# Expert weight loads issued by ScalarE instead of the sync queue

**Trace summary.** How to read it: one execution, slowest core, us unless ns; L and a number is a source line. 1 busy time by engine, 2 the same in 40 slices (tenths; PEclk the granted TensorE clock), 3 DMA queues, 4 the chain that set the end, 5 groups by cost and what they waited for, 6 DMA issues and landing times. The chain is left out here.

```text
span 749.1 us, 15380 instructions
## 1 busy us (share of the span) xinstructions
PE 620.5 (83%) x4518; PEld 519.7 (69%) x4519; DVE 408.0 (54%) x1174; ACT 304.4 (41%) x959; POOL 303.2 (40%) x422
## 2 busy tenths in 40 slices
PE   0844999599699989898998964379999999999991
PEld 0743867376477666676775654369999999999991
DVE  0352567247574857657486353325555555555551
ACT  1302256236344536345453431035555444444550
POOL 5012114205652847647364666403334333333332
PEclk9985699759675969669596685599999999999997
DMA  9322247637645776737666462212222223323321
GB/s 258 141 84 60 53 124 144 151 78 136 177 114 102 195 145 174 144 87 202 115 181 116 140 117 70 74 38 44 42 42 42 42 43 43 45 43 44 46 23 16
DMA packets 82057, 73.73 MB, mean 98 GB/s; under 512 B 17114, under 2 KB 74034, under 8 KB 81954
## 3 DMA queue, kind: packets, MB, share of 16 engines
q1 hardware_dynamic: 54072, 52.52, 26.1%
q0 software_dynamic: 26560, 19.80, 18.6%
q10 hardware_dynamic: 1376, 0.82, 0.5%
HBM read 45.42 MB, written 16.55 MB: 83 GB/s over the span
## 5 line engine op out<-in xcount | busy, mean ns | idle before, releaser
L838 ACT ACTIVATE probs<-pT 89x356 f32<-89x356 f32 x192 | 88.5, 463 | 180.0 <-PE pT L576 179.7
L1436 POOL DMA_INDIRECT out_rows<-work,gate_row x52 | 90.4, 1739 | 168.4 <-DMA out_rows<-work,gate_row 82.6
L1117 DVE TENSOR_REDUCE mx<-pS 89x2 f32<-89x356 f32 x192 | 96.4, 521 | 82.5 <-PE pS L562 80.1
L741 PE MATMUL pV<-experts,vboth 128*128 x624 | 111.7, 328 | 0.9 <-DVE work L1278 0.9
L562 PE MATMUL pS<-kdiag,qpack 96*89 96x356 f32 x192 | 81.0, 427 | 29.6 <-DMA kdiag<-qk_lo 20.9
L741 PEld LDWEIGHTS pV<-experts,vboth 128*128 128x128 f32 x624 | 101.0, 191 | 2.2 <-issue 1.2
L1270 DVE TENSOR_TENSOR vboth<-stage_s 128x384 f32<-128x384 f32 x104 | 58.1, 558 | 56.6 <-ACT stage_s L928 56.6
L576 PE MATMUL pT<-qpack,kdiag 98*89 98x178 f32 x384 | 75.9, 293 | 9.9 <-DMA qpack<-mT 9.1
L576 PEld LDWEIGHTS pT<-qpack,kdiag 98*89 98x89 f32 x384 | 66.9, 192 | 17.6 <-DMA qpack<-mT 10.8
L1352 POOL DMA_INDIRECT slots<-slot_rows,rowi x64 | 67.9, 1061 | 25.4 <-issue 23.1
L918 ACT COPY xn2T<-pX 128x128 f32<-128x128 f32 x52 | 13.9, 266 | 137.1 <-PE pX L715 137.1
(11 more groups left out here) (244 smaller groups left out, 1265.0 us busy)
## 6 DMA issues: line engine op xcount, KB each, us to landing
xs<-slots SPq DMA_DIRECT2D x52, 97.0 KB, 1.9
experts<-in_L_ffn_w_fast SPq DMA_DIRECT2D x8, 576.0 KB
experts<-in_L_ffn_h_fast POOLq DMA_DIRECT2D x8, 576.0 KB, 17.8
stage_s<-in_L_ffn_w_slow SPq DMA_DIRECT2D x8, 576.0 KB
qpack<-qk_hi SPq DMA_DIRECT2D x32, 133.5 KB
kdiag<-qk_hi SPq DMA_DIRECT2D x64, 66.8 KB
experts<-in_L_ffn_w_fast SPq DMA_DIRECT2D x8, 384.0 KB
stage_s<-in_L_ffn_w_slow SPq DMA_DIRECT2D x8, 384.0 KB
```

What stands on the lines that cost most here:

```text
L741: last = mm(pV[:, 0:C], hid[par][:, k * 128:(k + 1) * 128], experts[:, bass.ds(ew, 1), c0:c0 + C].rearrange("p a w -> p (a w)"), start=(k ...
L838: sc.activation(probs[:, u % UR].rearrange("p h t -> p (h t)"), pT[u % 2][0:HT, 0:2 * T], ACT.Exp).then_inc(ex_ok[u % UR], 1)
L1117: v.tensor_reduce(mx[:, :, pp, a], pS[u % 2][0:HT, 0:2 * T].rearrange("p (h t) -> p h t", h=2), AX.X, ALU.max).then_inc(mx_ok[u % UR], 1)
L1436: g.indirect_dma_start(out, bass.IndirectOffsetOnAxis(ap=gate_row[r][:, 1:2].bitcast(U32), axis=0), ygate[r % 2], None, compute_op=ALU.add ...
```

**Old kernel.**

- time, median of 3 runs: 767.17 us (759.64 to 769.18)
- the profiled execution's own time / its span: 750.88 us / 749.1 us
- TensorE matmul / VectorE / ScalarE / GpSimd busy: 620.5 / 408.0 / 304.4 / 303.2 us
- mean granted TensorE clock of the profiled execution: 0.839
- DMA queue q1 (hardware): 54072 packets, 52.52 MB, 26.1% of 16 engines
- DMA queue q0 (software, GpSimd): 26560 packets, 19.80 MB, 18.6%
- DMA queue q10 (hardware): 1376 packets, 0.82 MB, 0.5%

**Reference program.**

```python
h = _L0_tok_ref(x, W, b, cls_token)            # patches @ W + b, class token ahead
h = jnp.concatenate([h, txt], axis=1)          # 16 x 178 x 192
h = h + attn(layernorm(h))                     # 12 heads of 16, softmax(q k + 1) v
h = h + ffn(layernorm(h))
# ffn, for each of 8 experts, gates of the two best experts of a token:
W1 = wf1 + mg1 * ws1 + hf1
h_ = jnp.square(jnp.maximum(flat_x @ W1 + bb1, 0.0))
W2 = wf2 + mg2 * ws2 + hf2
y = h_ @ W2 + bb2
acc = acc + ge[:, None] * y
```

**Modification.** The three weight loads of a turn leave the sync queue. ScalarE issues the fast part and the up parts of the slow part at its unit 0, and the down part at its unit 11, with the waits that the sync queue had. The destinations, sources, sizes and semaphores are the same.

```diff
--- before.py
+++ after.py
@@ -394,14 +394,6 @@
                     sp.wait_ge(xn_ok, n(b, 2))
                 load_rows(hA[b % 2], b, hA_in[b % 2])
 
-            def load_fast(e):
-                for dst, src in expert_loads(expert(e), w_fast1, w_fast2, e):
-                    sp.dma_start(dst, src).then_inc(fast_in, 16)
-
-            def load_slow(e, parts, done):
-                for dst, src in expert_loads(stage_s, w_slow1, w_slow2, e)[parts]:
-                    sp.dma_start(dst, src).then_inc(done, 16)
-
             def spread_heads(f):
 
                 q, k = qpack[f % NBUF], kdiag[f % NBUF]
@@ -427,21 +419,6 @@
                         settle(sp)
                         sp.wait_ge(h2_out[r1 % 2], 32 * (r1 // 2))
                     load_rows(hR[r1 % 2], r1, hR_in[r1 % 2])
-                if s == 3:
-                    sp.wait_ge(a_pre, PRE_STAGE)
-                    sp.wait_ge(t_pre, PRE_T)
-                    sp.wait_ge(v_pre, PRE_V)
-                    sp.wait_ge(g_pre, PRE_G)
-                e = weight_turn(s)
-                if on(e):
-                    if e:
-                        sp.wait_ge(hebb_in, 48 * e)
-                    load_fast(e)
-                e = weight_turn(s - 1)
-                if on(e):
-                    if e:
-                        sp.wait_ge(up_prep, e)
-                    load_slow(e, slice(0, 2), slow_up_in)
                 if on(f):
                     if f >= NBUF:
                         sp.wait_ge(st_ps[(UNITS - 1) % UR], un(f - NBUF, UNITS - 1))
@@ -453,11 +430,6 @@
                     for r0, r9 in ((0, 80), (80, HT)):
                         sp.dma_start(out[r1 * T:r1 * T + T, :].rearrange("(a p) c -> p a c", a=2)[r0:r9],
                                      hR[r1 % 2][r0:r9]).then_inc(h2_out[r1 % 2], 16)
-                if on(e):
-                    if e:
-                        sp.wait_ge(down_prep, e)
-                    load_slow(e, slice(2, 3), slow_down_in)
-
             run_steps(step)
 
             sp.wait_ge(tab_ok, 1)
@@ -821,6 +793,14 @@
                 pr, f, g, bk, r0 = (batch(s, o) for o in (-1, 0, 1, 2, 4))
                 k = pair_of(s)
 
+                def load_fast(e):
+                    for dst, src in expert_loads(expert(e), w_fast1, w_fast2, e):
+                        sc.dma_start(dst, src).then_inc(fast_in, 16)
+
+                def load_slow(e, parts, done):
+                    for dst, src in expert_loads(stage_s, w_slow1, w_slow2, e)[parts]:
+                        sc.dma_start(dst, src).then_inc(done, 16)
+
                 def slot_channels(c):
 
                     if c == 0 and k > 1:
@@ -829,6 +809,25 @@
                     sc.copy(slot_rows[0:HT, :, c, 0:C], xn2[:, i:i + 2].rearrange("p b a c -> p (b a) c")).then_inc(slot_cp, 1)
 
                 for u in range(UNITS):
+                    if u == 0 and s == 3:
+                        act.wait_ge(a_pre, PRE_STAGE)
+                        act.wait_ge(t_pre, PRE_T)
+                        act.wait_ge(v_pre, PRE_V)
+                        act.wait_ge(g_pre, PRE_G)
+                    e = weight_turn(s)
+                    if on(e) and u == 0:
+                        if e:
+                            act.wait_ge(hebb_in, 48 * e)
+                        load_fast(e)
+                    e = weight_turn(s - 1)
+                    if on(e) and u == 0:
+                        if e:
+                            act.wait_ge(up_prep, e)
+                        load_slow(e, slice(0, 2), slow_up_in)
+                    if on(e) and u == 11:
+                        if e:
+                            act.wait_ge(down_prep, e)
+                        load_slow(e, slice(2, 3), slow_down_in)
                     if on(bk):
                         act.wait_ge(st_ps[u % UR], un(bk, u))
                         if u >= UR:
```

**Forecast.** The prediction took TensorE to be busy most of the time in the attention steps, often below full clock. Its terms, +13 + 4 + 3 - 10 = +10 us, gave 777 us, range 760 to 796.

**Effect.** Run time went up by 3.0%.

| | before | changed |
|---|---|---|
| median of all executions | 768.17 us (4 runs, 759.64 to 775.02) | 775.51 us (4 runs, 773.37 to 776.01) |
| profiled execution / its span | 750.88 / 749.1 us | 773.37 / 771.5 us |
| mean granted TensorE clock | 0.839 | 0.823 |
| TensorE matmul busy in steps 3 to 17 | 295.97 us of 332.22 | 307.06 us of 351.36 |

The changed kernel is slower: ratio 1.0299, 95% interval 1.023 to 1.0367. The ratio is formed from the faster executions of each kernel alone. The profiled execution of the kernel before (750.88 us) is faster than all four of its timed ones, so the two profiles lie 22.5 us apart, three times as far as the medians.

A forecast was written before the change was run, and what follows sets the result against it.

The forecast's parts named there:

- The stall at unit 11: Even steps: the exponential waits for VectorE's merge and the down load's issue, 1.9 us later; seven steps give 13 us.
- The forecast's strongest rival: TensorE's spread-copy waits vanish wholly, lower clock hides ScalarE's delays: 751 us; chance 0.07 for faster by over 2%.
- The issue of the three fast loads at unit 0: Odd steps: 1.57 us of issue ahead of the first exponential, counted as half a microsecond in eight steps, 4 us.
- The fast load's early wait for the accumulating loads: Early on, ScalarE inherits this wait once or twice, partly while TensorE is held up anyway: 3 us.
- The gain at the spread copies: Head-spreading copies no longer queue behind the weights; of TensorE's 16.4 us of waits for them, 10 us come back.

**Why the prediction was right, and which of its steps were not.**

**The main cause.** ScalarE now waits, between two exponentials, until VectorE has merged the down weights of the expert before. Program order on ScalarE turns a wait that only a load needs into a wait of the exponential of unit 11, and TensorE's last values of the batch wait for that. In the profile of the changed kernel TensorE loses 12.1 us there in six waits, where the kernel before has none, and an even step at full clock takes 20.03 us in place of 17.94. That this wait raises the time by itself is shown by adding it alone to the kernel before, with every load left in the sync queue. The time was then 770.35 us (763.40 to 783.66 in six executions) against 758.90 (747.02 to 768.81 in nineteen). With the wait one unit earlier it was 777.48 us (772.06 to 786.15 in four) against 766.69 (754.96 to 774.90 in seven). These are 11.5 and 10.8 us by medians; the whole change cost 7.3 us in its own rounds and 11.1 us on another chip.

**A second cost, which does not add to the first.** The loads on ScalarE also cost time where nothing stalls at unit 11. With the down load issued at the end of ScalarE's step the kernel took 770.68 us against 758.90. And VectorE's merge of the down weights was moved from its unit 10 to its unit 8, with the loads on ScalarE and with them in the sync queue. On one chip, in the same rounds, by medians:

| | loads in the sync queue | loads on ScalarE |
|---|---|---|
| merge where it was | 768.66 us | 779.78 us (the changed kernel) |
| merge two units earlier | 758.01 us | 769.89 us (no stall) |

The loads on ScalarE cost 11.1 us in the upper row, with the stall, and 11.9 us in the lower one, without. The earlier merge gains about as much with no stall to remove (10.7 us) as with one (9.9 us). So the wait alone is enough for a loss of the size seen, but how the loss of the changed kernel is shared between the wait and the loads is not shown. For the down load alone put back into the sync queue, with its wait, the ratio is 1.0013 (0.9918 to 1.0108) and the median 0.9% above that of the kernel before.

**The stall at unit 11: forecast 1.9 us a step, 13 us in seven steps.** The mechanism and the size in one step were right: 2.1 us in full-clock steps, of which 1.4 to 1.6 us are the wait and the rest the issue of the load, 0.4 us in the trace. There were six such waits, as no exponential follows the seventh wait for a merge. As a term of the sum the 13 us are not shown, though, since behind a full-clock even step TensorE waits for the spread copies anyway: 3.5 to 5.5 us without the stall, 1.3 to 2.4 us with it in the changed kernel. What the stall takes, the next step gives back, and an even and an odd step together take no longer (the first row of the table below).

**The clock: not in the sum, and where the time went.** Of the 19.1 us that the steps with loads grew by between the two profiles, 11.1 are matmuls of the same number at a lower granted clock, 0.73 in place of 0.77. Below are the pairs of an even step and the odd one behind it, steps 6 to 15, from the profiles of all eleven executions. Five of them have a wait for the merge ahead of the exponential of unit 10 or 11, six have none. Full clock stands for a mean granted clock of 0.97 or more.

| pair of steps | without the wait | with the wait |
|---|---|---|
| even at full clock, odd lower | 19 pairs, mean 48.2 us (44.9 to 51.2) | 20 pairs, mean 47.9 us (44.6 to 50.8) |
| odd at full clock, even lower | 9 pairs, mean 43.6 us (42.4 to 46.2) | none |
| both lower | 2 pairs, 47.6 and 51.6 us | 5 pairs, mean 50.9 us (48.4 to 53.5) |

The changed kernel does not lose its time in pairs with an even step at full clock, though it lengthens that step; it has lost the cheap pairs. The kernel before had four of those among its five pairs, the changed kernel none, and 18.4 of the 19.1 us fall into these ten steps. Of the seven odd steps from 5 to 17, full clock was granted in 7 of 14 with all loads in the sync queue and no such wait, in 3 of 28 with the loads, or all but the down load, on ScalarE and no stall, and in none of 35 with the wait (14 of these with all loads in the sync queue). So the wait and the loads on ScalarE each go together with the loss of the full-clock odd steps, which fits that their costs do not add. The steps of one execution hang together, and these are eleven executions: it is a link seen in profiles, and why it holds is not shown. The forecast's strongest rival had the lower clock hide ScalarE's delays; in these profiles the lower clock is the larger part of the loss.

**The issue of the three fast loads at unit 0: forecast 4 us.** This step missed. The first two steps with loads take 32.53 us in the changed kernel and 32.57 before, with all six issues on ScalarE: it has that time to spare while it waits for TensorE. The profile puts 9.2 us of the exponentials' idle time down to issue, but TensorE waited only 2.0 us in one place for the exponentials of the transposed scores, against 0.8 us before.

**The fast load's early wait for the accumulating loads, which ScalarE inherits: forecast 3 us.** It missed as well. The wait is there: ScalarE issued the fast loads of step 5 only at 149.71, and the exponential behind them came at 151.24. But TensorE waited until 150.25 for another transfer, the copy of the maxima (`qpack<-mT`), and its transposed scores were there at 150.85, so ScalarE's delay is 0.4 us at most. That step took 33.46 us in place of 35.34, at a clock of 0.64 in place of 0.57.

**The gain at the spread copies: forecast 10 us back.** This step failed in its mechanism. TensorE's waits for them went from 16.4 to 12.3 us, and with the down load alone put back into the sync queue, the other five loads still on ScalarE, they were 26.6 us. They follow the step that comes before them: without a stall, TensorE waits 3.5 to 5.5 us at the head of the step behind a full-clock even step, 0.8 to 1.9 us behind a full-clock odd step, and not at all behind a low-clock one (the kernel before, and the one with the down load put back). Behind full-clock even steps it was 4.7 and 5.5 us before, 3.5 to 5.1 us with five of the six loads on ScalarE, and 4.3 to 6.6 us with all six there and the early merge. A queue of their own for the weights brings nothing that shows. The Trainium skill says on its page "DMA: Bandwidth & Descriptors", under "Issuing engines are not separate DMA queues", that DMAs started by different engines run on the same 16 DMA engines and interleave, and that only the sequencer's time to start them is saved. The traces agree as far as this goes: with all six weight loads in another queue TensorE waited no less for the copies (4.3 to 6.6 us against 4.7 and 5.5).

So the forecast of 777 us against 775.51 measured owes much to luck. The stall was where and as large as forecast, and the wait alone does cost about 11 us; but two of the costs were not there, the gain of 10 us was not there either, and the time went mainly by way of the clock, which the sum left out. By the ratio of 1.0299 the change also lies beyond the 2% within which the forecast thought it most likely to stay.

**What stays open.** How much of the loss is the wait's and how much the loads' is open, as is why either keeps the full clock off the odd steps. What the loads on ScalarE cost without a stall shows in the steps at full clock as a few tenths of a microsecond at most: step 9 took 16.55 us with the early merge and the loads on ScalarE, 16.16 us with them in the sync queue, and even steps 18.00 us against 17.80 to 18.62.

**What to carry to other kernels.**

Before a load moves to the queue of a computing engine, look up what its wait depends on and when that is done in the trace: the issue is cheap where the engine has idle time, but the wait stops everything behind it in program order, and here the merge ended 1.5 us after the exponential had been ready. If the load must stay there, bring the work that it waits for forward into an idle stretch of its own engine: one changed number took the stall away (even steps of 18.00 us). Run that same edit on the kernel without the stall too, or its gain is put down to the wrong cause: it gave 9.9 us with the stall and 10.7 us without. Compare steps at the same granted clock before totals: a full-clock even step was 1.9 to 2.1 us longer in each of the three profiles with the down load and its wait on ScalarE (up to 2.4 at a mean clock of 0.97 or 0.98), while totals of one kernel spread over 37 us. Then add up neighbouring steps, since the next one may give the loss back.

**What the runs showed of the hardware.**

Even steps of the kernel before took 17.94 us at a granted clock of 1.00 (the level of 2.4 GHz) and 25.36 to 28.93 us at mean clocks of 0.73 down to 0.59 (most of the step at 1.2 GHz), and the two kinds follow each other in an order that differs from execution to execution of the same kernel: with the early merge and the loads on ScalarE, the odd step at full clock was step 9 in one profile and step 15 in another. Behind a full-clock even step TensorE stood for 3.5 to 5.5 us before the copies had landed, and the odd step then ran at a mean clock of 0.57 to 0.70 (the kernel before, and the one with the down load put back into the sync queue). The kernel before took between 739.81 and 777.18 us on one chip.
